# Five norms: loads issued beside them, a first norm fed in eighths, and an add spread over the sweep's last pass

## Chip, cores and metric

One core of a Trainium2 chip. The metric is the device time of one execution in microseconds (us), median of three runs. A profile of one more execution is beside it.

## The reference, cut to what matters

`x` is (4 images, 128 channels, 64, 64) in float32. Two layers follow each other:

```
x = x + mamba_block(norm_over_channels(x))        # a scan over 4096 positions, then a projection
t = tokens(x);  t = t + mixture_of_8_experts(norm(t))
x = x + sweep(norm_over_channels(x))              # below
t = tokens(x);  t = t + spectral_filters(norm(t)) + autoregressive(norm(t))
```

The sweep walks over the image four times: rows downwards, rows upwards, columns to the right, columns to the left. In each step `new = slice + relu(conv1d(previous new, w, b))`, with a kernel of 9 and 128 channels, so the steps of one pass depend on each other in a chain. In the last pass (columns to the left) it starts with column 63 as it stands, makes columns 62 to 1, and leaves column 0 as the pass before made it. What the last pass leaves is added to `x`.

## The kernel before, in words

Channels lie on the 128 partitions; the 16384 tokens (4 images of 4096) lie along the free dimension. Two big tiles are held in SBUF: `wide` (its middle part is called `xh`) and, after the mamba stage, `x_sb` (called `x`). The kernel is a row of stages. Each is a function that opens a block: every engine runs its own list of instructions in it, waits inside are on semaphores, and at the end of the block all engines meet before the next stage begins. So work of two stages never overlaps.

The order of `metaformer` (L1993): `load_consts`, `load_x`, `norm_0`, `load_mamba`, `mamba`, `load_proj`, `norm_m1`, `project`, `norm_t0`, `load_experts`, `experts`, `norm_c1`, `load_sweep`, `choice`, `sweep`, `add`, a clearing of all semaphores with a barrier (`Scope.recycle`), `norm_t1`, `ar`, `turn`, `forward`, `spectral`, `inverse`. In the trace, numbers in tile names are left out: `norm_m1` appears as `norm_m`, `norm_t0` and `norm_t1` as `norm_t`, `norm_c1` as `norm_c`.

`load_stage` (L56) is a stage of SyncE (SP) alone: it issues one DMA for each buffer and waits until all have landed. `load_x` is one DMA of 8 MB in 128 rows of 64 KB; `load_proj` loads the same 8 MB into `x_sb` ahead of four small weights.

`layernorm_stage` (L70) works on 32 tiles of 512 columns, four tiles to a round, eight rounds. For each tile TensorE makes the mean over the partitions (L116), VectorE subtracts it (L192), ScalarE squares (L178); for each round TensorE makes four variances (L126), ScalarE takes the root (L183), TensorE turns it (L137), VectorE inverts (L201), TensorE spreads it (L150) and VectorE multiplies (L210, L212). SP has nothing to do in it. The order is written out by hand, the rounds staggered by two.

`sweep_stage` (L1109) has its state in `run`, two slots of one line for 4 images, and works in two groups of two images. One step of one group: nine matmuls (L1214) into a bank, relu with bias on ScalarE (L1294) into `part`, an add of the line of `xh` on VectorE (L1263, in `finish`) into the other slot of `run`, which the next step's matmuls read, and a copy of the new line back into `xh` on ScalarE (L1297). The groups take turns, so that one group's matmuls run while the other's relu and add are made. Passes 1 and 2 have contiguous lines in `xh`, passes 3 and 4 have lines with a step of 64 elements. Beside it the stage mixes filter matrices and splits them into three bfloat16 parts (`round_high`, `take_high`, `round_mid`, `take_mid`), which SP stores; the last of these, `take_mid(3)` at the end of VectorE's list, is followed by four stores. `add_stage` (L1304) is one VectorE instruction over all 16384 columns.

Of the kernel before, what the change touches and what calls it, by code (L numbers as in the profile page):

```python
# [15 lines left out]
ALU = mybir.AluOpType  # L16
# [4 lines left out]
IMG = 4  # L21
# [45 lines left out]
            sp.wait_ge(moved, 16 * len(pairs))  # L67


def layernorm_stage(nc, tag, consts, src, dst, scale, bias, gamma=None):  # L70

# [10 lines left out]
    with ExitStack() as ctx:  # L84
# [21 lines left out]
        def cols(m):  # L106
            return slice(m * NT, (m + 1) * NT)

        @block.tensor
        def _(pe):  # L110
            def mean(m):
                if m >= GROUP * ROUNDS:
                    return
                if m >= MEANS:
                    pe.wait_ge(centred, m - MEANS + 1)
                nc.tensor.matmul(mean_bank[:, m % MEANS], consts["mean"][:], src[:, cols(m)],  # L116
                                 start=True, stop=True).then_inc(mean_ready, 1)

            def var(r):
                if not 0 <= r < ROUNDS:  # L120
                    return
                pe.wait_ge(squared, GROUP * (r + 1))
                if r:
                    pe.wait_ge(std_ready, r)
                for t in range(GROUP):
                    mm = nc.tensor.matmul(var_bank[32 * t:32 * (t + 1), :], consts["mean"][:, 0:32],  # L126
                                          square[:, r % 2, t], start=True, stop=True)
                mm.then_inc(var_ready, 1)

            def turn(r):  # L130
                if not 0 <= r < ROUNDS:
                    return
                pe.wait_ge(std_ready, r + 1)
                if r:
                    pe.wait_ge(rstd_ready, r)
                for k in range(BLOCK):
                    mm = nc.tensor.transpose(turn_bank[:, k].rearrange("p t c -> p (t c)"),  # L137
                                             deviation[:, r % 2, 128 * k:128 * (k + 1)], consts["ident"][:])
                mm.then_inc(turned, 1)

            def spread_out(r, t):
                if not 0 <= r < ROUNDS:
                    return
                m = GROUP * r + t
                if t == 0:
                    pe.wait_ge(rstd_ready, r + 1)
                if m >= SPREADS:
                    pe.wait_ge(normed, m - SPREADS + 1)
                for k in range(BLOCK):
                    mm = nc.tensor.transpose(spread_bank[:, m % SPREADS, 128 * k:128 * (k + 1)],  # L150
                                             rstd[:, r % 2, k, t:t + 1].to_broadcast([C, C]), consts["ident"][:])
                mm.then_inc(spread, 1)

            for m in range(MEANS):
                mean(m)
            for r in range(STEPS):
                turn(r - 2)
                mean(GROUP * r + MEANS)
                mean(GROUP * r + MEANS + 1)
                spread_out(r - 2, 0)  # L160
                mean(GROUP * r + MEANS + 2)
                spread_out(r - 2, 1)
                var(r - 1)
                spread_out(r - 2, 2)
                mean(GROUP * r + MEANS + 3)
                spread_out(r - 2, 3)
# [939 lines left out]
SPAN = 2 * NT  # L1106


def sweep_stage(nc, tag, w, a, m_all, m_dram):  # L1109
    with ExitStack() as ctx:  # L1110
        s = Scope(nc, ctx, tag)
        run = s.sb("run", [C, 2, IMG, SIDE + 2 * EDGE])
# [17 lines left out]
        rounded_high = s.sem("rounded_high")  # L1130
        rounded_mid = s.sem("rounded_mid")
        high_taken = s.sem("high_taken")
        low_made = s.sem("low_made")
        stored = [s.sem(f"stored{p}") for p in range(3)]
        block = ctx.enter_context(nc.Block())
        view = a.rearrange("c (b h w) -> c b h w", b=IMG, h=SIDE)
        G = IMG // 2

        def slices(axis, at, images=slice(0, IMG)):
# [80 lines left out]

        @block.vector
        def _(dve):
            def take_high(b):

                dve.wait_ge(rounded_high, b + 1)
                if b:
                    dve.wait_ge(low_made, b)
                nc.vector.tensor_tensor(rest[:], mixed[:].rearrange("c u n -> c (u n)"), parts[:, 0],
                                        ALU.subtract).then_inc(high_taken, 1)
# [18 lines left out]
            for k, (axis, d) in enumerate(PASSES):  # L1248
# [10 lines left out]
                def finish(t, slot, at, k=k, axis=axis):  # L1259
                    for g in range(2):  # L1260
# [2 lines left out]
                        nc.vector.tensor_tensor(run[:, 1 - slot, g * G:(g + 1) * G, EDGE:EDGE + SIDE],  # L1263
                                                part[:, g].rearrange("c (b l) -> c b l", b=G),
                                                line(axis, at, g), ALU.add).then_inc(ready, 1)

                each_step(dve, k, finish)
            take_mid(3)

        @block.scalar  # L1270
        def _(act):
# [27 lines left out]

                each_step(act, k, place)  # L1300
            round_mid(3)


def add_stage(nc, tag, x, y):  # L1304

    with ExitStack() as ctx:
        s = Scope(nc, ctx, tag)
        added = s.sem("added")
        block = ctx.enter_context(nc.Block())

        @block.vector
        def _(dve):
            nc.vector.tensor_tensor(x, x, y, ALU.add).then_inc(added, 1)
            dve.wait_ge(added, 1)

QS = 2 * FILTERS
# [667 lines left out]
def metaformer(nc, a, out):  # L1993

    Scope.semaphores = []
    with ExitStack() as ctx:
# [18 lines left out]
        with ExitStack() as held:  # L2015
# [2 lines left out]
            wide = held.enter_context(nc.sbuf_tensor("wide", [C, PAD + TOK + PAD], F32))  # L2018
            xh = wide[:, PAD:PAD + TOK]

            load_stage(nc, "load_x", [(xh, a["x"])])
            layernorm_stage(nc, "norm_0", consts, xh, xh, 1 + 1e-5, 1e-6 * 1e-5)
            with ExitStack() as inner:
                names = ["order", "in", "x_proj", "dt_proj", "out_proj", "sum_sel", "skip_d", "mask", "columns",
                         "a_log", "conv_w"]
                w = buffers(inner, names)
                load_stage(nc, "load_mamba", [(w[n][:], a[n]) for n in names])
                w["x"], w["dt"], w["out"] = w["x_proj"], w["dt_proj"], w["out_proj"]
                w["d"] = w["skip_d"]
                for n, first, count in COLUMNS:  # L2030
# [2 lines left out]
            with ExitStack() as inner:  # L2033
                x = inner.enter_context(nc.sbuf_tensor("x_sb", [C, TOK], F32))
                w = buffers(inner, ["gamma", "beta", "w_p", "b_p"], tag="proj")
                load_stage(nc, "load_proj", [(x[:], a["x"])] + [(w[n][:], a[n]) for n in w])
                layernorm_stage(nc, "norm_m1", consts, xh, xh, 1.0, 1e-5, gamma=w["gamma"][:, 0:1])
                project_stage(nc, "project", w, xh, x)

                layernorm_stage(nc, "norm_t0", consts, x, xh, 1.0, 1e-5)  # L2040
                with ExitStack() as moe:
                    names = ["router", "expert", "bias", "router_b", "index", "ident_b", "pick"]
                    w = buffers(moe, names)
                    load_stage(nc, "load_experts", [(w[n][:], a[n]) for n in names])
                    experts_stage(nc, "experts", consts, w, wide[:, PAD:], x)

                layernorm_stage(nc, "norm_c1", consts, x, xh, 1.0, 1e-6)
                with ExitStack() as ar:
                    names = ["log_weights", "gumbel", "sigma", "segment_of", "m_u_all"]
                    w = buffers(ar, names)  # L2050
# [3 lines left out]
                    with ExitStack() as sweep:  # L2054
                        own = ["sweep", "sweep_b", "branch_of", "filter_of"]
                        sw = dict(small, **buffers(sweep, own))
                        load_stage(nc, "load_sweep", [(w[n][:], a[n]) for n in names] + [(sw[n][:], a[n]) for n in own])
                        choice_stage(nc, "choice", w)
                        sweep_stage(nc, "sweep", sw, xh, a["m_all"], m_dram)
                    add_stage(nc, "add", x[:], xh)  # L2060

                    Scope.recycle(nc)
                    layernorm_stage(nc, "norm_t1", consts, x, xh, 1.0, 1e-5)
                    autoregressive_stage(nc, "ar", w, xh, x)
# [124 lines left out]
```

## Time and profile before

| what | us |
|---|---|
| median of 3 runs | 7915.34 (7914.07 to 7920.69) |
| the profiled execution | 7919.05 |
| its span, first to last instruction | 7916.9 |
| busy: PE, DVE, ACT, POOL | 6425.1, 5296.1, 4337.9, 3614.9 |
| mamba stage, about | 109 to 4396 of the span |
| sweep stage, about | 5065 to 6097 of the span |

PE is TensorE's matmuls, DVE VectorE, ACT ScalarE, POOL GpSimd, SPq the DMA queue of SyncE. The profile's chain of waits followed back from the last instruction covers only the last stage (about 1% of the span), so for the stages before it the order of time (the timeline) is the view to read: since all engines meet between stages, the length of a stage with little work in it stands there as idle time of every engine.

### The profile page before, as it was taken

What the parts mean: (1) busy time and instruction counts of PE and PEld (TensorE: products, weight loads), DVE (VectorE), ACT (ScalarE), POOL (GpSimd) and SP (SyncE); (2) the same over time, 40 slices, a digit from 0 to 9 for tenths busy, and PEclk for the clock granted to TensorE, in tenths of its full rate; (3) what the DMA queues carried; (4) which work ended last, traced back from release to release, by engine and by line L of the source; (5) the groups of instructions that cost most, each with busy time, mean ns of one, the idle gap of its engine ahead of it and who ended that gap; (6) DMA issues with size and microseconds to landing.
All of it is one profiled execution on the core that took longest, in us unless ns stands there. A gap on an engine that the chain in (4) does not pass through costs nothing. (4 is left out here: it accounts for less than half of the span.)

```text
span 7916.9 us, 160020 instructions
## 1 busy us (share of the span) xinstructions
PE 6425.1 (81%) x54519; PEld 4139.6 (52%) x54536; DVE 5296.1 (67%) x6243; ACT 4337.9 (55%) x7436; POOL 3614.9 (46%) x4198
## 2 busy tenths in 40 slices
PE   5777777777777777777777789799998769999996
PEld 2333333333333333333333344599998438888883
DVE  3888888888888888888888578311122336666663
ACT  3777777777777777777777211233333124444441
POOL 0888888888888888888888100000000000000000
PEclk8999898899999988999999999999999979999998
DMA  1111111111111111111111100100000262222226
GB/s 70 57 57 57 57 57 57 57 57 57 57 57 58 57 57 57 57 57 57 57 57 57 59 5 0 39 13 1 15 4 3 95 210 64 64 63 62 64 64 191
DMA packets 303277, 452.93 MB, mean 57 GB/s; under 512 B 32556, under 2 KB 161964, under 8 KB 298428
## 3 DMA queue, kind: packets, MB, share of 16 engines
q1 hardware_dynamic: 265392, 371.36, 14.2%
q10 hardware_dynamic: 37420, 76.33, 2.8%
q8 instruction: 174, 2.85, 0.2%
q14 instruction: 291, 2.38, 0.1%
HBM read 330.15 MB, written 117.47 MB: 57 GB/s over the span
## 5 line engine op out<-in xcount | busy, mean ns | idle before, releaser
L707 DVE TENSOR_TENSOR_SCAN mamba_h<-mamba_decay,mamba_carry,mamba_inject 128x512 f32<-128x512 f32 x2048 | 2471.3, 1258 | 513.7 <-PE mamba_inject L419 287.5
L807 POOL TENSOR_TENSOR mamba_h<-mamba_h,mamba_c_rep 128x512 f32<-128x512 f32 x2048 | 2607.6, 1273 | 160.4
L419 PE MATMUL mamba_inject<-sb_ident,mamba_prod 128*128 128x128 f32 x8200 | 1324.2, 297 | 652.9 <-DVE mamba_h L707 462.1
L598 ACT ACTIVATE mamba_decay<-mamba_dt_rep,sb_a_log 128x512 f32<-128x512 f32 x2052 | 1434.8, 713 | 743.4 <-DMA mamba_dt_rep<-dt_kept 401.4
L419 PEld LDWEIGHTS mamba_inject<-sb_ident,mamba_prod 128*128 128x128 f32 x8200 | 1003.7, 151 | 1511.9 <-DVE mamba_h L707 944.7
L799 POOL TENSOR_TENSOR mamba_carry<-mamba_h,mamba_zero 128x1 f32<-128x1 f32 x2048 | 880.3, 430 | 314.7 <-DVE mamba_h L707 314.3
L1214 PEld LDWEIGHTS sweep_bank<-sweep_run,sb_sweep 128*128 128x128 f32 x9000 | 1005.5, 191 | 4.2 <-DVE sweep_run L1253 2.5
L1214 PE MATMUL sweep_bank<-sweep_run,sb_sweep 128*128 128x128 f32 x9000 | 1006.3, 273 | 0.0
L590 ACT ACTIVATE mamba_prod<-mamba_dtu_t,mamba_b_t 128x256 f32<-128x256 f32 x2056 | 969.2, 496 | 0.0
L1864 ACT ACTIVATE spectral_g<-spectral_g_bank 128x1024 f32<-128x1024 f32 x512 | 524.5, 1024 | 616.2 <-PE spectral_g_bank L1828 616.0
L1847 DVE COPY spectral_g<-spectral_g_bank 128x1024 f32<-128x1024 f32 x512 | 626.9, 1224 | 349.4 <-PE spectral_g_bank L1828 338.5
L698 DVE TENSOR_TENSOR mamba_prod<-mamba_dtu_t,mamba_b_t 128x1024 f32<-128x1024 f32 x514 | 803.6, 1564 | 3.7 <-ACT mamba_dtu_t L580 3.7
L1263 DVE TENSOR_TENSOR sweep_run<-sweep_part,wide 128x128 f32<-128x128 f32 x500 | 168.7, 337 | 829.9 <-ACT sweep_part L1294 829.8
L433 PE MATMUL mamba_y_bank<-mamba_h,sb_sum_sel 128*32 128x512 f32 x4104 | 609.4, 669 | 10.7 <-POOL mamba_h L807 10.6
L1828 PE MATMUL spectral_g_bank<-spectral_phi,m_stack 96*128 96x128 bf16 x8192 | 553.6, 220 | 58.3 <-DMA spectral_phi<-phi_hat 42.9
L1789 PE MATMUL spectral_y_bank<-spectral_g,spectral_x 128*16 128x128 f32 x16640 | 554.8, 274 | 0.9 <-issue 0.9
L1828 PEld LDWEIGHTS spectral_g_bank<-spectral_phi,m_stack 96*128 96x128 bf16 x8192 | 460.3, 98 | 174.2 <-issue 146.7
L371 PE MATMUL mamba_front<-mamba_x_in,sb_conv_w 128*128 128x512 f32 x1056 | 523.6, 619 | 1.8 <-ACT mamba_x_in L515 1.8
L1789 PEld LDWEIGHTS spectral_y_bank<-spectral_g,spectral_x 128*16 128x16 f32 x16640 | 409.4, 96 | 71.1 <-issue 23.4
L1297 ACT ACTIVATE wide<-sweep_run 128x128 f32 x500 | 183.8, 368 | 346.4 <-DVE sweep_run L1263 346.4
L382 PE MATMUL mamba_front<-mamba_x_in,sb_in 128*128 128x512 f32 x130 | 125.9, 1069 | 299.2 <-ACT mamba_u L527 299.2
L1294 ACT ACTIVATE sweep_part<-sweep_bank,sb_sweep_b 128x128 f32<-128x128 f32 x500 | 183.9, 368 | 292.5 <-PE sweep_bank L1214 292.5
(255 smaller groups left out, 6618.3 us busy)
## 6 DMA issues: line engine op xcount, KB each, us to landing
mamba_dt_rep<-dt_kept SPq DMA_DIRECT2D x520, 256.0 KB
mamba_c_rep<-c_kept ACTq DMA_DIRECT2D x259, 256.0 KB
dt_kept<-mamba_dt SPq DMA_DIRECT2D x65, 512.0 KB, 2.8
y_within<-spectral_y SPq DMA_DIRECT2D x264, 64.0 KB, 2.0
spectral_y_t<-y_within SPq DMA_DIRECT2D x66, 256.0 KB, 3.8
yhat<-spectral_z SPq DMA_DIRECT2D x33, 512.0 KB, 2.8
uhat<-forward_shared SPq DMA_DIRECT2D x8, 2048.0 KB, 14.0
spectral_a<-uhat SPq DMA_DIRECT2D x32, 512.0 KB
```

Of the source, the lines that this page charges most:

```text
L419: mm = nc.tensor.transpose(inject[:, n % 3, C * t:C * (t + 1)], prod[:, j % 2, t, k].rearrange("p n c -> p (n c)"), consts["ident"][:])
L433: mm = nc.tensor.matmul(y_bank[32 * k:32 * (k + 1), half], w["sum_sel"][:], h[:, PARTS * (b % 3) + k], start=False, stop=(j == QUADS - 1), ...
L590: nc.scalar.activation(prod[:, j % 2, t, :, part], dtu_by_32[:, t], ACT.Identity, scale=b_t[:, q % 2, t, n:n + 1]).then_inc(prod_act, 1)
L598: nc.scalar.activation(decay[:, n % DECAYS], dt_rep[:, k], ACT.Exp, scale=neg_a[:, n:n + 1]).then_inc(decayed, 1)
L698: nc.vector.tensor_tensor(prod[:, j % 2, :, :, part], dtu_by_32, factor, ALU.mult).then_inc(prod_dve, 1)
L707: nc.vector.tensor_tensor_scan(h[:, PARTS * (b % 3) + k], decay[:, n % DECAYS], inject[:, n % 3], carry[:, v, n:n + 1], ALU.mult, ALU.add) ...
L799: nc.gpsimd.tensor_tensor(carry[:, v, n:n + 1], h[:, PARTS * (n // PARTS % 3) + n % PARTS, NT - 1:NT], zero[:], ALU.add).then_inc(carried, 1)
L807: nc.gpsimd.tensor_tensor(h[:, at], h[:, at], c_rep[:, j], ALU.mult).then_inc(weighed, 1)
L1214: mm = nc.tensor.matmul(bank[:, g, 0:G * SIDE], w["sweep"][:, k, j], run[:, slot, g * G:(g + 1) * G, j:j + SIDE], start=(j == 0), stop=(j ...
L1789: mm = nc.tensor.matmul(y_bank[32 * tile:32 * tile + ROWS, c // 4 % 2, c % 4], x[:, f, first:first + ROWS], g[:, half, part, f], start=(pa ...
L1828: mm = nc.tensor.matmul(g_bank[:, c % 2, e], m_stack[:, h, BUILD * c + e], phi[:, h], start=True, stop=True)
L1847: copy(g[:, h, :, :, BUILD * c:BUILD * (c + 1)].rearrange("d r f e -> d (r f) e"), g_bank[:, c % 2].rearrange("d e r f -> d (r f) e")).the ...
```

## The change

Four load stages go and one shrinks. `layernorm_stage` gets two new arguments. With `from_dram`, SP issues the 8 MB of the input as eight DMAs, each with a semaphore of its own, and TensorE waits for part k before the mean of tile 4k. `also` is a list of loads that SP issues (after the eighths, if there are any) and waits for at the end of its list in that norm. `norm_0` takes the input in eighths and the 11 mamba loads; `norm_m1` the 8 MB into `x_sb`, with the four small weights still loaded in a stage ahead of it; `norm_t0` the seven loads of the experts; `norm_c1` the nine of `choice` and `sweep`. `add_stage` goes: in pass 4 VectorE adds a finished line to `x` (`add_line`, both operands of `x` with a step of 64) right behind the add of `finish` of the same group, one line later than it was made; after the loop it adds line 1 and column 0, and then does `take_mid(3)`.

```diff
-def layernorm_stage(nc, tag, consts, src, dst, scale, bias, gamma=None):
+def layernorm_stage(nc, tag, consts, src, dst, scale, bias, gamma=None, from_dram=None, also=()):
...
+        EIGHTH = GROUP * ROUNDS // 8
+        if from_dram is not None:
+            part_loaded = [s.sem(f"part_loaded{k}") for k in range(8)]
+        also_loaded = s.sem("also_loaded")
+
+        @block.sync
+        def _(sp):
+            if from_dram is not None:
+                for k in range(8):
+                    part = slice(k * EIGHTH * NT, (k + 1) * EIGHTH * NT)
+                    sp.dma_start(src[:, part], from_dram[:, part]).then_inc(part_loaded[k], 16)
+            for to, source in also:
+                sp.dma_start(to, source).then_inc(also_loaded, 16)
+            if also:
+                sp.wait_ge(also_loaded, 16 * len(also))
...
+                if from_dram is not None and m % EIGHTH == 0:
+                    pe.wait_ge(part_loaded[m // EIGHTH], 16)
...
-def sweep_stage(nc, tag, w, a, m_all, m_dram):
+def sweep_stage(nc, tag, w, a, x, m_all, m_dram):
...
+            def add_line(at, slot, g):
+                images = slice(g * G, (g + 1) * G)
+                tile = x_view[:, images, :, bass.ds(at, 1)].rearrange("c b h o -> c b (h o)")
+                nc.vector.tensor_tensor(tile, tile, run[:, slot, images, EDGE:EDGE + SIDE],
+                                        ALU.add).then_inc(summed_x, 1)
...
+                        if k == 3:
+                            dve.wait_ge(ready, made[3] + 2 * t + (g + 1))
+                            add_line(at + 1, slot, g)
...
+            dve.wait_ge(ready, made[3] + 2 * steps[3] + 2)
+            for g in range(2):
+                add_line(1, steps[3] % 2, g)
+            nc.vector.tensor_tensor(x_view[:, :, :, 0], x_view[:, :, :, 0], view[:, :, :, 0],
+                                    ALU.add).then_inc(summed_x, 1)
             take_mid(3)
...
-def add_stage(nc, tag, x, y):
...
-            load_stage(nc, "load_x", [(xh, a["x"])])
-            layernorm_stage(nc, "norm_0", consts, xh, xh, 1 + 1e-5, 1e-6 * 1e-5)
...
-                load_stage(nc, "load_mamba", [(w[n][:], a[n]) for n in names])
+                layernorm_stage(nc, "norm_0", consts, xh, xh, 1 + 1e-5, 1e-6 * 1e-5, from_dram=a["x"],
+                                also=[(w[n][:], a[n]) for n in names])
...
-                load_stage(nc, "load_proj", [(x[:], a["x"])] + [(w[n][:], a[n]) for n in w])
-                layernorm_stage(nc, "norm_m1", consts, xh, xh, 1.0, 1e-5, gamma=w["gamma"][:, 0:1])
+                load_stage(nc, "load_proj", [(w[n][:], a[n]) for n in w])
+                layernorm_stage(nc, "norm_m1", consts, xh, xh, 1.0, 1e-5, gamma=w["gamma"][:, 0:1],
+                                also=[(x[:], a["x"])])
...
-                    load_stage(nc, "load_experts", [(w[n][:], a[n]) for n in names])
+                    layernorm_stage(nc, "norm_t0", consts, x, xh, 1.0, 1e-5,
+                                    also=[(w[n][:], a[n]) for n in names])
...
-                        load_stage(nc, "load_sweep", [(w[n][:], a[n]) for n in names] + [(sw[n][:], a[n]) for n in own])
+                        layernorm_stage(nc, "norm_c1", consts, x, xh, 1.0, 1e-6,
+                                        also=[(w[n][:], a[n]) for n in names] + [(sw[n][:], a[n]) for n in own])
...
-                    add_stage(nc, "add", x[:], xh)
```

## Rows read from the trace of the kernel before

**Rows 1.** Windows, load_proj: stretch, length, busy of five engines, clock, DMA share, GB/s.

```profile
4394.50:4419.10 24.60, 0.00 (x0) 0.01 (x1) 0.00 (x0) 0.00 (x0) 1.26 (x1) 0.58 0.83 344
```

**Rows 2.** Timeline, to mamba's start: start, us, engine, line, operation [idle before <-releaser].

```profile
1.21 0.41 SPq L66 DMA_DIRECT2D sb_mean<-in_mean  x1
3.61 0.33 SPq L66 DMA_DIRECT2D wide<-in_x  x1
25.73 10.73 PE L116 MATMUL norm_mean<-wide,sb_mean 128*128 128x512 f32 x20 [25.73 <-PEq L58]
...
97.78 2.48 DVE L210 TENSOR_TENSOR wide<-wide,norm_spread 128x512 f32<-128x512 f32 x4 [0.74 <-PE norm_spread L150]
109.11 1.71 DVE L732 TENSOR_TENSOR sb_conv_w<-sb_conv_w,sb_in 128x128 f32<-128x128 f32 x8 [8.85 <-PEq L58]
```

**Rows 3.** DMA issues of the whole run: count, KB each, us from issue to landing.

```profile
sweep_raw<-in_m_all SPq DMA_DIRECT2D x4, 2048.0 KB, 7.8
sb_m_u_all<-in_m_u_all SPq DMA_DIRECT2D x1, 768.0 KB, 4.7
wide<-in_x SPq DMA_DIRECT2D x1, 21.7
```

**Rows 4.** Timeline, load_proj and the start of norm_m1.

```profile
4396.09 0.36 SPq L66 DMA_DIRECT2D x_sb<-in_x  x1
4419.13 10.52 PE L116 MATMUL norm_m_mean<-wide,sb_mean 128*128 128x512 f32 x20 [25.50 <-PEq L58]
```

**Rows 5.** Timeline, from project to norm_t0, a boundary without a load stage.

```profile
4527.71 8.82 PE L116 MATMUL norm_t_mean<-x_sb,sb_mean 128*128 128x512 f32 x20 [1.22 <-PEq L833]
4527.74 0.06 DVE L215 MEMSET norm_t_bias<- 128x1 f32 x1 [0.36 <-PEq L833]
```

**Rows 6.** Timeline, end of norm_t0 and start of experts.

```profile
4597.85 2.48 DVE L210 TENSOR_TENSOR wide<-wide,norm_t_spread 128x512 f32<-128x512 f32 x4 [0.74 <-PE norm_t_spread L150]
4606.85 0.27 DVE L1065 MEMSET experts_split<- 128x256 uint32 x1 [6.52 <-PEq L58]
```

**Rows 7.** Timeline, end of norm_c1, load_sweep and start of choice.

```profile
5038.89 2.48 DVE L210 TENSOR_TENSOR wide<-wide,norm_c_spread 128x512 f32<-128x512 f32 x4 [0.74 <-PE norm_c_spread L150]
5044.04 0.33 SPq L66 DMA_DIRECT2D sb_log_weights<-in_log_weights  x1
...
5057.15 0.16 DVE L1373 TENSOR_TENSOR choice_logit<-sb_log_weights,sb_gumbel 128x4 f32<-128x4 f32 x1 [15.77 <-PEq L58]
```

**Rows 8.** Lines, 5085 to 5330 (pass 1; first row), 5845 to 6089 (pass 4).

```profile
L1263 DVE TENSOR_TENSOR sweep_run<-sweep_part,wide 128x128 f32<-128x128 f32 x122 | 35.7, 292 | 209.4 <-ACT sweep_part L1294 209.4
...
L1263 DVE TENSOR_TENSOR sweep_run<-sweep_part,wide 128x128 f32<-128x128 f32 x121 | 46.3, 383 | 196.9 <-ACT sweep_part L1294 196.9
L1297 ACT ACTIVATE wide<-sweep_run 128x128 f32 x122 | 51.8, 424 | 88.5 <-DVE sweep_run L1263 88.5
L1214 PE MATMUL sweep_bank<-sweep_run,sb_sweep 128*128 128x128 f32 x2186 | 244.3, 273 | 0.0
```

**Rows 9.** Timeline, the sweep's end, add, start of norm_t1.

```profile
6089.63 0.38 DVE L1263 TENSOR_TENSOR sweep_run<-sweep_part,wide 128x128 f32<-128x128 f32 x1 [1.63 <-ACT sweep_part L1294]
...
6091.44 1.23 DVE L1236 TENSOR_TENSOR sweep_parts<-sweep_rest,sweep_parts 128x1024 bf16<-128x1024 f32 x1 [1.44 <-ACT sweep_parts L1285]
6096.83 17.23 DVE L1313 TENSOR_TENSOR x_sb<-x_sb,wide 128x16384 f32<-128x16384 f32 x1 [4.17 <-PEq L1110]
6115.82 10.38 PE L116 MATMUL norm_t_mean<-x_sb,sb_mean 128*128 128x512 f32 x20 [26.81 <-PEq L53]
```

**Rows 10.** Timeline, turn: an 8 MB store was issued at 6274.52, small stores behind it.

```profile
6277.15 0.69 DVE L1493 COPY turn_out<-turn_bank 128x512 f32<-128x512 f32 x1 [0.16 <-PE turn_bank L1472]
...
6296.42 0.69 DVE L1493 COPY turn_out<-turn_bank 128x512 f32<-128x512 f32 x1 [16.87 <-DMA turned<-turn_out]
```

**Rows 11.** DMA, 4395 to 4420: all packets of load_proj by size.

```profile
DMA packets 720, 8.46 MB, mean 338 GB/s; under 512 B 464, under 2 KB 592, under 8 KB 592
```

**Rows 12.** Timeline, norm_m1: ScalarE loads the tables of its root.

```profile
4428.48 1.28 ACT L183 ACT_TABLE_LOAD   x1
```

More of the change, by code:

```diff
@@ L1132, in sweep_stage @@
         high_taken = s.sem("high_taken")
+        summed_x = s.sem("summed_x")
         low_made = s.sem("low_made")
@@ L1136, in sweep_stage @@
         view = a.rearrange("c (b h w) -> c b h w", b=IMG, h=SIDE)
+        x_view = x.rearrange("c (b h w) -> c b h w", b=IMG, h=SIDE)
         G = IMG // 2
@@ L1301, in _ @@
             round_mid(3)
-def add_stage(nc, tag, x, y):
[L1306 to L1314, printed above, removed]
 QS = 2 * FILTERS
@@ L2035, in metaformer @@
                 w = buffers(inner, ["gamma", "beta", "w_p", "b_p"], tag="proj")
-                load_stage(nc, "load_proj", [(x[:], a["x"])] + [(w[n][:], a[n]) for n in w])
-                layernorm_stage(nc, "norm_m1", consts, xh, xh, 1.0, 1e-5, gamma=w["gamma"][:, 0:1])
+                load_stage(nc, "load_proj", [(w[n][:], a[n]) for n in w])
+                layernorm_stage(nc, "norm_m1", consts, xh, xh, 1.0, 1e-5, gamma=w["gamma"][:, 0:1],
+                                also=[(x[:], a["x"])])
                 project_stage(nc, "project", w, xh, x)
-                layernorm_stage(nc, "norm_t0", consts, x, xh, 1.0, 1e-5)
                 with ExitStack() as moe:
@@ L2043, in metaformer @@
                     w = buffers(moe, names)
-                    load_stage(nc, "load_experts", [(w[n][:], a[n]) for n in names])
+                    layernorm_stage(nc, "norm_t0", consts, x, xh, 1.0, 1e-5,
+                                    also=[(w[n][:], a[n]) for n in names])
                     experts_stage(nc, "experts", consts, w, wide[:, PAD:], x)
-                layernorm_stage(nc, "norm_c1", consts, x, xh, 1.0, 1e-6)
                 with ExitStack() as ar:
@@ L2056, in metaformer @@
                         sw = dict(small, **buffers(sweep, own))
-                        load_stage(nc, "load_sweep", [(w[n][:], a[n]) for n in names] + [(sw[n][:], a[n]) for n in own])
+                        layernorm_stage(nc, "norm_c1", consts, x, xh, 1.0, 1e-6,
+                                        also=[(w[n][:], a[n]) for n in names] + [(sw[n][:], a[n]) for n in own])
                         choice_stage(nc, "choice", w)
-                        sweep_stage(nc, "sweep", sw, xh, a["m_all"], m_dram)
-                    add_stage(nc, "add", x[:], xh)
+                        sweep_stage(nc, "sweep", sw, xh, x[:], a["m_all"], m_dram)
                     Scope.recycle(nc)
```

## Prediction

> **What bounds the kernel now.** The page comes first: PE is busy 81% of the span, but the long stages (mamba, sweep, spectral) aren't touched in their inner order, and the chain of waits ends within the last stage. So I read the timeline at each boundary that the diff names, looking for stretches in which every engine waits, and checked one with the windows. In load_proj all engines together do one GpSimd instruction in 24.6 us, DMA is at 0.83 and TensorE's clock falls to 0.58 [rows 1]: the time there is a transfer and nothing else. The reader should see the same shape at each load: a late first instruction whose idle time is released by the block end, such as 25.73 us on PE ahead of norm_0 and 8.85 us on DVE ahead of mamba [rows 2], 25.50 on PE ahead of norm_m1 [rows 4], 6.52 on DVE ahead of experts [rows 6], 15.77 on DVE ahead of choice [rows 7]. The add is one 17.23 us DVE instruction with PE idle for 26.81 us around it [rows 9]. The sweep's own bound is PE: in pass 4 its matmuls have 0.0 us of idle time in 244.3 us, about 2.01 us for each of 122 half steps [rows 8].
>
> **The change part by part.** What an ordinary boundary costs I take from project to norm_t0: 0.36 us on DVE [rows 5].
>
> *Input in eighths.* The input is issued at 3.61 and PE starts at 25.73 [rows 2]. A part has 1 MB, between 768 KB (4.7 us to landing) and 2048 KB (7.8 us) [rows 3]; on the line between them 4.7 + 256/1280 x 3.1 = 5.3 us. PE then starts at 3.61 + 5.3 + 0.1 for the semaphore = 9.0, a gain of **16.7 us**, with 14.2 and 17.3 as ends. The added wait stands on PE ahead of the mean of every fourth tile; behind it in PE's list are that round's turns, variances and spreads, so a late part would stop all. The parts come every (21.7 - 7.8)/6 = 2.3 us [rows 3], the last near 25.1. PE needs ten tiles' means, two and a half parts, in 10.73 us [rows 2], that is 4.3 us a part at the start, so only the first part is waited for. That parts land in the order of issue I read from turn: stores issued behind an 8 MB one on SP's queue stood still until it was through, 16.87 us [rows 10].
>
> The Trainium skill gives another price here: DMA: Bandwidth & Descriptors, section Bandwidth, has 6.15 us of engine time for 1 MB, and SBUF — State Buffer adds a fixed 2 us to every transfer. By these a part would land after about 8.2 us (an estimate from those pages), the start would be near 11.9 and the whole gain 2.9 us smaller. The rows speak against it: twice the size took 7.8 us [rows 3].
>
> *Loads of mamba.* The 11 DMAs follow the eighths on the same queue and are in by about 31, long before norm_0 ends. That end was 97.78 + 2.48 = 100.26, mamba's first DVE work 109.11 [rows 2]: 109.11 - 100.26 - 0.36 = **8.5 us**. The stage's head is DVE's list of scalings and memsets, so nothing else is late next.
>
> *load_proj.* Four small loads remain. The first issue stays at 4396.09 [rows 4], the last comes three issues of some 0.47 us later, 4397.5. In load_consts the next stage's first issue came 3.61 - 1.21 = 2.40 us behind the last issue [rows 2]; so norm_m1 starts at 4399.9 instead of 4419.13: **19.2 us** (17 if they take the 4.7 us of the 768 KB load). The 8 MB then need 21.7 us beside a norm of 78 us that does not touch `x_sb`; SP's wait at its end costs nothing.
>
> *Loads of experts.* 4606.85 - (4597.85 + 2.48) - 0.36 = **6.2 us** [rows 6].
>
> *Loads of choice and sweep.* The norm's last DVE work ends at 5041.37, choice starts at 5057.15: 15.8 - 0.36 = **15.4 us** [rows 7]. 2.67 us passed before load_sweep's first issue, against 0.36 at the plain boundary; if that belongs to the norm's end and not to SP it stays, and the gain is 12.7. I take 15.4, since at the other norms no such gap is seen.
>
> *The add.* 17.23 us go, and one boundary of 0.36 [rows 9]. In its place come 62 x 2 + 2 line adds of 128 elements and one of 256. None of them is in the trace. The nearest is the add of `finish`, 0.292 us with contiguous lines and 0.383 with one strided read [rows 8]; `add_line` has a strided read and a strided write. From below it is 0.29; from above the sum of a strided read add and ScalarE's strided copy, 0.383 + 0.424 = 0.81 us. I take 0.45, nearest to the row with one stride. DVE has 196.9/121 = 1.63 us idle ahead of each `finish` [rows 8], which covers both ends. If that cover went, PE would wait only after another 0.75 us or so: from the end of a group's matmuls the relu and the add take about 1.25 us, the other group's matmuls 2.01. The added wait on `ready` is for an instruction DVE itself has done. At the end three line adds and the 256 elements (together about 2.0 us) follow the last `finish`, which ends at 6090.01, and `take_mid` follows them at 6092.0 instead of 6091.44 [rows 9]; its four stores set the stage's end, so 0.5 us is lost (0 to 1.9). Net 17.23 + 0.36 - 0.5 = **17.1 us**.
>
> *Work beside the loads.* A DVE copy took 0.69 us while an 8 MB store was moving and 0.69 after it [rows 10], so I take no slowing of SBUF work, though that was a store and not a load. ScalarE's table loads are 1.28 us each [rows 12], none of them beside a full queue; two in norm_0 and one each in norm_m1 and norm_c1 now will be. The 8 MB go in 128 packets of 64 KB (720 - 592) [rows 11], eight to each of 16 DMA engines, 21.7/8 = 2.7 us each. A table load costs nothing more or one packet more: 0 to 11 us for four; I take 1.
>
> *Clock.* After 1.22 us idle PE made ten means in 8.82 us, after 25.5 us in 10.52 [rows 4, 5]. Idle times shrink to about 6 (norm_m1), 10 (norm_t1) and 3 us (experts), between these; 0 to 1.7 us each, I take 0.
>
> Sum: 16.7 + 8.5 + 19.2 + 6.2 + 15.4 + 17.1 - 1 = 82 us. The profiled execution took 7919.05 (span 7916.9), so 7837 by its own time; it lies 3.7 us above the median, and from the median 7915.3 - 82 gives **7833**.
>
> **Rivals.**
> *Fetches stuck behind the input.* If table loads and code wait for the whole backlog and not for a packet, norm_0's first square waits from about 12 to 25, norm_m1's root from 9 to 22 us after its start, norm_c1's some 5 us: 13 + 13 + 5 = 31 us lost, 7864. For it: stores behind 8 MB waited for all of it [rows 10]; against it: they were on the same queue. The Trainium skill's DMA: Bandwidth & Descriptors, section Queues, rings and completion order, says that a DMA engine takes turns between queues packet by packet; by that the loss is at most the packets counted above. No run here shows it.
>
> *The parts don't come in order.* If the eight copies share the engines evenly, the first lands with the last, and norm_0 starts near 25.4 as before: the 16.7 us stay, 7850. Against it the same row of turn.
>
> *The line add sets the sweep's pace (slower).* From 1.63 + 0.75 = 2.4 us for a line add on, PE waits in each of 124 half steps; above 2.4 + 82/124 = 3.05 us the kernel is slower than before. At 3.3 us it gives 7833 + 0.9 x 124 = 7945. For it: both `x` operands step over 64 elements; against it: no row with a stride goes above 0.43 us.
>
> **How the numbers follow.** The forecast 0.82, fetches 0.07, parts out of order 0.06, line add 0.02, something that eats nearly all of it 0.03. About 0.2% (16 us) can be told from no change; the first three are all faster by more, 0.95; same 0.03; slower 0.02. With the worst ends together the gain is 14.2 + 8.0 + 17 + 5.7 + 12.7 + 15.7 = 73 less 11 for table loads, 62 us or 7853; with the best 17.3 + 8.7 + 19.4 + 6.3 + 15.5 + 17.6 and 5 for the clock, 90 us or 7825. The spread of the runs adds some 3 us: 7822 to 7855, which takes in the second rival.
>
> **What would show it.** norm_0's first mean at 8.3 to 11.4 us and no idle time of PE on a part after that; mamba, norm_m1, experts and choice starting 0.3 to 0.4 us (norm_m1 about 4 us) behind the stage before; the line add near 0.45 us with L1214's idle time still near 0; norm_t1 about 2 us behind the sweep's last landing. The forecast is wrong if the norms come out longer than their 72 to 78 us, or if mamba's or the sweep's own length moves by more than a few us.

## Result and profile after

The kernel after took 7833.72 us (median of 4 runs, 7830.42 to 7836.3), the kernel before, on the same chip, 7914.7 (7913.31 to 7920.69): ratio 0.9897, 95% interval 0.9882 to 0.9912. The profiled execution took 7836.3, its span is 7834.5; 82.4 us of span are gone. The stretches where they went, each from a row of before to the one of after that answers to it:

| stretch | before, us | after, us | gone | predicted |
|---|---|---|---|---|
| span's start to norm_0's first mean [rows 2] | 25.73 | 8.34 | 17.39 | 16.7 |
| norm_0's last VectorE work to mamba's first [rows 2] | 8.85 | 0.33 | 8.5 | 8.5 |
| load_proj's first issue to norm_m1's first mean [rows 4] | 23.04 | 3.88 | 19.16 | 19.2 |
| norm_t0's last VectorE work to experts [rows 6] | 6.52 | 0.40 | 6.12 | 6.2 |
| norm_c1's last VectorE work to choice [rows 7] | 15.78 | 0.32 | 15.46 | 15.4 |
| sweep's last `finish` to norm_t1's first mean, start to start [rows 9] | 26.19 | 11.27 | 14.92 | 17.1 |
| sum | | | 81.6 | 83.1, less 1 |

The lines of the kernel after's timeline at these boundaries, in order of time (start, us, engine, line, operation, [idle before <-what ended it]):

```profile
3.66 4.01 SPq L119 DMA_DIRECT2D wide<-in_x  x8
8.34 10.30 PE L134 MATMUL norm_mean<-wide,sb_mean 128*128 128x512 f32 x20 [8.34 <-DMA wide<-in_x]
9.21 1.67 SPq L121 DMA_DIRECT2D sb_dt_proj<-in_dt_proj  x1
...
15.70 6.21 SPq L121 DMA_DIRECT2D sb_mask<-in_mask  x1
...
80.02 2.48 DVE L228 TENSOR_TENSOR wide<-wide,norm_spread 128x512 f32<-128x512 f32 x4 [0.74 <-PE norm_spread L168]
82.83 1.30 DVE L750 TENSOR_TENSOR sb_conv_w<-sb_conv_w,sb_in 128x128 f32<-128x128 f32 x6 [0.33 <-PEq L84]
...
4371.35 0.36 SPq L66 DMA_DIRECT2D proj_gamma<-in_gamma  x1
...
4375.20 0.33 SPq L121 DMA_DIRECT2D x_sb<-in_x  x1
...
4375.23 9.22 PE L134 MATMUL norm_m_mean<-wide,sb_mean 128*128 128x512 f32 x15 [6.34 <-PEq L58]
...
4385.44 1.28 ACT L201 ACT_TABLE_LOAD   x1
...
4555.11 0.27 DVE L1083 MEMSET experts_split<- 128x256 uint32 x1 [0.40 <-PEq L84]
...
4987.54 0.16 DVE L1387 TENSOR_TENSOR choice_logit<-sb_log_weights,sb_gumbel 128x4 f32<-128x4 f32 x1 [0.32 <-PEq L84]
...
6020.12 0.38 DVE L1290 TENSOR_TENSOR sweep_run<-sweep_part,wide 128x128 f32<-128x128 f32 x1 [1.28 <-ACT sweep_part L1329]
6020.41 1.18 DVE L1247 TENSOR_TENSOR x_sb<-x_sb,sweep_run 128x128 f32 x3
6021.46 0.90 DVE L1301 TENSOR_TENSOR x_sb<-x_sb,wide 128x256 f32<-128x256 f32 x1
...
6022.26 1.25 DVE L1263 TENSOR_TENSOR sweep_parts<-sweep_rest,sweep_parts 128x1024 bf16<-128x1024 f32 x1
...
6031.39 2.90 PE L134 MATMUL norm_t_mean<-x_sb,sb_mean 128*128 128x512 f32 x3 [11.89 <-PEq L53]
6031.42 0.06 DVE L233 MEMSET norm_t_bias<- 128x1 f32 x1 [7.92 <-PEq L53]
```

To see: the twenty first means of norm_0 follow each other without a wait on a later part; mamba, experts and choice begin 0.3 to 0.4 us behind the stage before; `x_sb`'s 8 MB are issued in the same moment in which norm_m1 begins. Of these boundaries the last is now the longest: VectorE waits 7.92 us in it.

The windows of norm_m1 after (stretch, length, busy of PE, PEld, DVE, ACT, POOL, granted clock, DMA share, GB/s), the first two while the 8 MB arrive:

```profile
4375.00:4384.00 9.00, 8.77 (x15) 3.84 (x16) 4.19 (x7) 3.22 (x6) 0.00 (x0) 0.70 0.92 366
4384.00:4396.00 12.00, 10.53 (x48) 4.15 (x46) 5.56 (x9) 5.84 (x9) 0.00 (x0) 1.00 0.98 426
```

And the groups of pass 4 after, 5775 to 6020, as in [rows 8]:

```profile
L1234 PE MATMUL sweep_bank<-sweep_run,sb_sweep 128*128 128x128 f32 x2190 | 244.7, 273 | 0.0
...
L1332 ACT ACTIVATE wide<-sweep_run 128x128 f32 x122 | 52.2, 428 | 88.5 <-DVE sweep_run L1290 88.5
L1247 DVE TENSOR_TENSOR x_sb<-x_sb,sweep_run 128x128 f32 x122 | 51.8, 425 | 0.0
L1290 DVE TENSOR_TENSOR sweep_run<-sweep_part,wide 128x128 f32<-128x128 f32 x122 | 46.7, 383 | 156.8 <-ACT sweep_part L1329 156.8
```

The line add takes 0.425 us, and VectorE's idle time ahead of a `finish` went from 1.63 to 156.8/122 = 1.29 us, less than the add's record, because instructions in a row overlap (above, the line adds' record starts at 6020.41 and that of `finish` ends at 6020.50). PE's idle time stays 0.0.

### The profile page after: what moved, and what is told of

Same layout as the page of the kernel before. It is cut to its first block and busy times, and to the rows that moved or that the text cites. A ratio compares the mean times of both kernels' runs of the same rounds, so it can differ in the third digit from the quotient of the medians.

```text
span 7834.5 us, 160352 instructions
## 1 busy us (share of the span) xinstructions
PE 6422.7 (82%) x54519; PEld 4135.6 (53%) x54536; DVE 5317.6 (68%) x6369; ACT 4335.1 (55%) x7436; POOL 3615.3 (46%) x4198
## 3 DMA queue, kind: packets, MB, share of 16 engines
q14 instruction: 292, 2.39, 0.1%
## 5 line engine op out<-in xcount | busy, mean ns | idle before, releaser
L725 DVE TENSOR_TENSOR_SCAN mamba_h<-mamba_decay,mamba_carry,mamba_inject 128x512 f32<-128x512 f32 x2048 | 2471.0, 1258 | 517.8 <-PE mamba_inject L437 291.5
```

What stands on the lines that cost most here:

```text
L725: nc.vector.tensor_tensor_scan(h[:, PARTS * (b % 3) + k], decay[:, n % DECAYS], inject[:, n % 3], carry[:, v, n:n + 1], ALU.mult, ALU.add) ...
```

## Experiments

**Does the add give what was said, without the loads?** e1 is the kernel before with only the sweep's edits; every load stage stays.

```diff
+                            add_line(at + 1, slot, g)
...
-                    add_stage(nc, "add", x[:], xh)
```

> The kernel before with only the add stage taken out and the line adds put into pass 4; all load stages as before. In the changed kernel the sweep's last VectorE work ends at 6023.51 and norm_t1's first matmul starts at 6031.39, 7.9 us later; from the kernel before I had expected 5.6 us there (4.17 to the add, 1.40 from the add's end less one boundary). Theory A: the 2.3 us more belong to where code pages fall at that place, and shift when the code ahead is of another length; here the step is then 5.6 us or some other value than 7.9, and the gain over the kernel before about 17 us if it is 5.6. Theory B: clearing the semaphores costs these 2.3 us whenever no 17 us add covers them; then it is 7.9 again and the gain is 15 us. Both: line add 0.42 us, no idle time of PE in pass 4. Rival C: the line adds slow the sweep; then the gain is under 12 us.

Measured: 7900.67 us, ratio 0.9981 (0.9971 to 0.9991), a gain of 15 us (7 to 23). The end of its sweep, from the timeline:

```profile
6084.18 0.37 DVE L1272 TENSOR_TENSOR sweep_run<-sweep_part,wide 128x128 f32<-128x128 f32 x1 [1.28 <-ACT sweep_part L1311]
...
6092.76 2.05 PE L116 MATMUL norm_t_mean<-x_sb,sb_mean 128*128 128x512 f32 x2 [9.19 <-PEq L53]
6092.78 0.06 DVE L215 MEMSET norm_t_bias<- 128x1 f32 x1 [5.23 <-PEq L53]
```

From the last `finish` to the first mean 8.58 us, so 17.6 gone where the prediction had 17.1 and the kernel after 14.9. The same edit gives 2.7 us more here: the loss lies not in the add but in what VectorE waits for behind it, 5.23 us against 7.92.

**What are the eighths worth?** e2 issues the input as one DMA, still inside norm_0; e3 puts the 11 mamba loads ahead of the eighths.

```diff
-        EIGHTH = GROUP * ROUNDS // 8
+        PARTS_OF_X = 1
+        EIGHTH = GROUP * ROUNDS // PARTS_OF_X
...
-                for k in range(8):
+                for k in range(PARTS_OF_X):
```

> The changed kernel with the input as one DMA inside norm_0 instead of eight. Theory: the eighths alone are worth the distance from the first part's landing to the last one's, so norm_0's first mean starts at about 25.5 instead of 8.34 and the time is 17 us above the changed kernel, about 7851. Rival: what counts is only that the load shares the norm's block (no block boundary, weights beside it); then it is within 3 us of 7834.

```diff
+            for to, source in also:
+                sp.dma_start(to, source).then_inc(also_loaded, 16)
             if from_dram is not None:
                 for k in range(8):
...
-            for to, source in also:
-                sp.dma_start(to, source).then_inc(also_loaded, 16)
```

> The changed kernel with mamba's 11 loads issued ahead of the eight parts. Theory (one queue, served in order of issue): 11 issues of 0.47 us put the first part's issue at about 8.9 and its landing at about 13.5, norm_0's first mean starts 5 us later than 8.34 and the time is about 7839. Rival (parts and other loads share the DMA engines without order): the start moves by less than 2 us, 7834 to 7836.

Measured: e2 7855.49 us (ratio 0.9927, 0.9910 to 0.9943), e3 7844.64 (0.9909, 0.9893 to 0.9926). The timelines, of e2

```profile
25.32 11.25 PE L135 MATMUL norm_mean<-wide,sb_mean 128*128 128x512 f32 x20 [25.32 <-DMA wide<-in_x]
...
6048.42 0.06 DVE L234 MEMSET norm_t_bias<- 128x1 f32 x1 [10.12 <-PEq L53]
```

and of e3:

```profile
8.57 3.92 SPq L121 DMA_DIRECT2D wide<-in_x  x8
...
14.41 5.87 PE L134 MATMUL norm_mean<-wide,sb_mean 128*128 128x512 f32 x7 [14.41 <-DMA wide<-in_x]
```

In e2 the start goes back to 25.32, 16.98 us, and 2.2 more are lost at the sweep's end: 19.2 us, where the medians are 21.8 apart (the two profiled executions only 11.3, as other stages, mamba by 4.8 us, are shorter in that of e2). So the 16.7 us belong to the parts. That they come in the order of issue shows in the kernel after: the first lands 4.6 us behind its issue, the last 18.3, and no mean but the first waits for one. In e3 each small DMA ahead of the parts costs its issue, about 0.47 us, and the first part lands 5.84 us behind its own issue instead of 4.68: 6.07 us in all, where 5 were expected. The other 5 us of e3 are spread over many stages, at most 1.7 us in one, and not accounted for.

**What is the wait behind the sweep?** e4 moves the clearing of the semaphores from the sweep's end to ahead of norm_c1.

```diff
+                Scope.recycle(nc)
...
-                    Scope.recycle(nc)
```

> The changed kernel with the clearing of the semaphores moved from behind the sweep to the end of experts, ahead of norm_c1. Theory A (the 2.3 us at the sweep's end belong to the place of the code): the sweep's end to norm_t1 falls from 7.9 to about 4.5 us, experts to norm_c1 rises from 0.32 to about 1.8 us, net 1 to 2 us faster, about 7832. Theory B (the clearing itself costs some 3.5 us wherever nothing covers it): experts to norm_c1 rises to about 3.7 us, net nothing, 7834.

Measured: 7834.05 us (0.9897, 0.9880 to 0.9913), no difference that can be told. Its timeline:

```profile
4918.75 0.06 DVE L233 MEMSET norm_c_bias<- 128x1 f32 x1 [1.42 <-PEq L53]
...
6033.69 0.06 DVE L233 MEMSET norm_t_bias<- 128x1 f32 x1 [4.03 <-PEq L1128]
```

At its new place the clearing makes the boundary 1.1 us longer (0.35 to 1.42; theory A had 1.8 us there, theory B 3.7), and behind the sweep 4.03 us remain. So the clearing is a small part. What the rest is shows from the landing of the stores on. VectorE's wait begins while the sweep's last four stores are still on their way; the last one is issued here (the kernel after, e1, e4) and lands 1.7 us later:

```profile
6025.22 0.42 SPq L1194 DMA_DIRECT2D m_parts<-sweep_parts  x1
...
6089.28 0.43 SPq L1176 DMA_DIRECT2D m_parts<-sweep_parts  x1
...
6031.40 0.43 SPq L1194 DMA_DIRECT2D m_parts<-sweep_parts  x1
```

From that landing to norm_t1's first matmul it takes 0.5 us in e4 (and in e7, e8 and e12, which clear at the same place), 1.8 us in e1 (and in e9), and 4.5 us in the kernel after (4.3 to 4.6 in e2, e3, e5, e6, e10 and e11). The DMA view, from the sweep's last VectorE work to norm_t1's start in 40 slices (busy share in tenths), of the kernel after (6023.5 to 6031.4), then of e1 (6087.5 to 6092.8) and e4 (6029.6 to 6033.7):

```profile
DMA  4472915639193570000000000000010000000000
q14 instruction: 1, 0.01, 0.4%
...
DMA  9247717932771592269159400000000000000010
...
DMA  9425592079525593065920993156930000000000
```

Behind the stores the kernel after has one packet of the kind "instruction", 2.06 us ahead of the matmul. Every kernel of its group has one there, 1.9 to 2.2 us ahead; in e1 it comes only 0.2 us ahead, and e4, e7, e8, e9 and e12 have none. So about 0.5 us are the plain boundary, 1.2 to 1.3 us the clearing, and 2.5 to 2.8 us go with the packet. In e2 (10.12 us) two more such packets come before the last store is issued.

The Trainium skill, Runtime: NRT & Kernel Launch, section Instruction fetch mechanics, says that a sequencer fetches its next block of instructions over a DMA queue of its own and mostly hides it. The trace agrees with the queue (q14) and, at this boundary, not with the hiding: it is 2.5 to 2.8 us longer where such a packet stands in it. That the packet causes the wait, and doesn't only go with it, was not tried by itself.

**From which price on does the line add slow the sweep?** e5 and e6 add the line four and seven more times (`EXTRA`), into an unused tile.

```diff
                             add_line(at + 1, slot, g)
...
+                            for e in range(EXTRA):
+                                nc.vector.tensor_tensor(spare[:, g, :, :, e], tile,
+                                                        run[:, slot, images, EDGE:EDGE + SIDE], ALU.add)
```

> The changed kernel with four more adds behind each line add of the loop in pass 4 (strided read of the same line of x, strided write into a spare tile that nothing reads; the output stays). A line add took 0.425 us, 0.39 in a row, so VectorE's work behind each add of the step becomes about 2.0 us, a half step 2.0 + 0.38 = 2.4 us of VectorE time. My prediction put the point from which PE waits at 2.4 us of added work (1.63 us idle plus 0.75 us of slack in the chain). Theory A (that sum): no change, 7834, PE without idle time in pass 4. Theory B (the slack is used up once and not in every step, so VectorE's own 2.01 us per half step is the bound, and 1.63 us is the point): about 0.35 us more in each of 124 half steps, 43 us, 7877.

> As the run before, with seven more adds: 3.1 us behind each add of the step. Theory A: 0.7 us over the 2.4, 124 times, 87 us: 7921. Theory B: 3.1 + 0.37 - 2.01 = 1.45 us over, 124 times, 180 us: 8014.

Measured: e5 7838.47 us (0.9893, 0.9876 to 0.9909), the same as the kernel after; e6 7927.95 (one run). The groups of 5860 to 5980 in e5

```profile
L1236 PE MATMUL sweep_bank<-sweep_run,sb_sweep 128*128 128x128 f32 x1077 | 120.4, 273 | 0.0
...
L1292 DVE TENSOR_TENSOR sweep_run<-sweep_part,wide 128x128 f32<-128x128 f32 x60 | 23.0, 383 | 3.0
```

and in e6:

```profile
L1236 PE MATMUL sweep_bank<-sweep_run,sb_sweep 128*128 128x128 f32 x804 | 101.7, 279 | 18.9 <-DVE sweep_run L1292 18.9
L1301 DVE TENSOR_TENSOR sweep_spare<-x_sb,sweep_run 128x128 f32<-128x128 f32 x312 | 97.0, 383 | 0.0
...
L1292 DVE TENSOR_TENSOR sweep_run<-sweep_part,wide 128x128 f32<-128x128 f32 x44 | 15.6, 354 | 0.0
```

By its time e5 fits theory A (7834 us) and not B (7877), and e6 comes near A's 7921 and not B's 8014. By the traces the mechanism is B's all the same, and both theories priced an add too high. A half step (one step of one group) has 18 matmul records, two for each of its nine matmuls, so e5 keeps 120/(1077/18) = 2.01 us and e6 needs 120/(804/18) = 2.69. In e6 VectorE has no idle time left: nine adds in 2.69 us, 0.30 each, though the records show 0.35 to 0.42 and the theories took 0.39. At 0.30 the eight adds behind `finish` are 2.39 us. By A's sum that slows nothing; by B's it is 2.69 - 2.01 = 0.68 us in each half step, 84 us over 124, and e6's sweep stage is 87 us longer than that of the kernel after. e5 still has 3.0/60 = 0.05 us of idle time. So the pace goes over to VectorE as soon as its own 2.01 us are full, at about 2.39 - 0.68 = 1.7 us of added work and not at the 2.4 us of the prediction: the 0.75 us that a single late `finish` may have are no gain for a queue that is late in every step.

**More of the same.** e7 takes five further waits off the path: the constants are loaded in norm_0 (no load_consts) with the input in ten parts, the first of one tile; the projection's four weights and the inverse matrix beside norm_0; the sweep's first 2 MB beside norm_c1; `x_kept` stored image by image beside ar instead of in turn; the clearing as in e4.

```diff
-        EIGHTH = GROUP * ROUNDS // 8
+        BOUNDS = [0, 1, 2] + list(range(4, GROUP * ROUNDS + 1, 4))
...
-                                also=[(w[n][:], a[n]) for n in names])
+                                also=[(w[n][:], a[n]) for n in names] + [(proj[n][:], a[n]) for n in proj]
+                                + [(inverse[:], a["inverse"])],
+                                first=[(consts[n][:], a[n]) for n in ("mean", "ident")])
...
+            for b in range(IMG):
+                sp.wait_ge(added, 4 + TILES * (b + 1))
+                sp.dma_start(x_dram[:, b * LEN:(b + 1) * LEN], x[:, b * LEN:(b + 1) * LEN]).then_inc(x_stored, 16)
```

> The changed kernel with the same step taken further: the two constants are loaded in norm_0 ahead of the input and the first eighth comes as tiles 0, 1 and 2 to 3; project's four weights and the inverse's matrix are loaded beside norm_0; the sweep's first 2 MB of filters beside norm_c1; x is stored image by image beside the autoregressive stage instead of ahead of the small stores of turn; the semaphores are cleared ahead of norm_c1. Theory (exposed transfers add up): norm_0's first mean at 4.3 instead of 8.34 (4.0 us), no stage of small loads ahead of norm_m1 (3.5), sweep's first matmul 2 us behind the stage's start instead of 8.5 (6.5), turn without the 16.9 us behind the 8 MB store but with some 5 us behind the last image's 2 MB (12), no load ahead of inverse (2): 28 us, about 7806. Rival: a transfer beside a stage costs that stage what it saves (the autoregressive stage, norm_c1 and the last mamba steps get longer): less than half of it, 7820 or more.

Measured: 7849.88 us (0.9910, 0.9894 to 0.9927), 16 us above the kernel after where 28 below were expected. From norm_m1's first mean on it was 22.8 us shorter (3436.5 against 3459.3), as meant; but mamba, whose code is untouched, took 66.41 us a tile instead of 65.73 (first to last store of `dt_kept`, 64 tiles). Five runs tell why. e8 is e7 without the two early buffers (projection weights, inverse matrix); e9 is the kernel after with only these two; e10 and e11 are the kernel after with unused buffers, never loaded, that move mamba's tiles by 864 and by 768 bytes; e12 is e7 with 32 bytes more, so that they move by 896. The edit of e11:

```diff
+            held.enter_context(nc.sbuf_tensor("spacer", [C, 192], F32))
```

> This is e7_more_beside without two of its edits: the projection's weights and the inverse matrix are loaded in stages of their own again, as in the kernel after, so that mamba's tiles lie at the addresses that they have in the kernel after. In e7 one of mamba's tiles took 66.41 us in the mean of 64 (after: 65.73), 43 us over the stage, while all that follows norm_m1's first matmul took 3436.5 us (after: 3459.3). Theory A, the place of mamba's tiles in SBUF costs those 43 us: mamba goes back to 65.7 us a tile, the 22.8 us behind norm_m1 stay, and 3.0 us are won at norm_0's start (first mean at 4.9 + 0.4 us instead of 8.34): 7834 - 25.8 = 7808 us (7800 to 7818). Theory B, what slows mamba is another of e7's edits (the constants and ten parts ahead of norm_0, the place of the code): mamba stays at 66.4 us a tile, and the time is 7808 + 43 = 7851 us (7843 to 7858). Theory C, the pace of mamba differs from run to run by that much: a value between, without relation to the edits, 7808 to 7851 us.

> The kernel after with only the two edits that e8 leaves out: the projection's four weights and the inverse matrix have their buffers from the start on and are loaded beside norm_0; load_proj and load_inverse go. By itself that saves load_proj's 3.9 us (norm_m1's first mean 3.88 us after the stage's first issue, 4371.35 to 4375.23 us in the kernel after) and what load_inverse costs at the end (next to nothing in e7, whose stretch from forward's start on was not shorter). Theory A (mamba's tiles moved in SBUF): 66.4 us a tile, + 43 us, 7834 - 4 + 43 = 7873 us (7862 to 7880). Theory B (another edit of e7 slows mamba): 65.7 us a tile, 7834 - 4 = 7830 us (7824 to 7836). Theory C (chance): between these, 7830 to 7873 us, and not in step with e8.

> The kernel after with nothing changed but unused buffers of the sizes that e9 allocates early, never loaded or read: mamba's tiles lie 864 bytes per partition further on, as in e9 (mamba_h at 189472 instead of 188608), which is a multiple of 32 but not of 64; load_proj and load_inverse stay. Theory A1, the tiles' place to a multiple of 64 bytes matters: mamba at 66.4 us a tile, 7834 + 43 = 7877 us (7866 to 7885). Theory A2, any other place in SBUF costs that: the same 7877 us, and e11 as well. Theory A3, not the place but e9's five more loads beside norm_0, or the code without load_proj, slowed mamba: 65.7 us a tile, 7834 us (7828 to 7839).

> The kernel after with one unused buffer of 768 bytes per partition ahead of mamba's: its tiles move by nearly as much as in e10, but by a multiple of 64 bytes (mamba_h at 189376). Theory A1 (multiple of 64): 65.7 us a tile, 7834 us (7828 to 7839). Theory A2 (any other place): 66.4 us a tile, 7877 us. Theory A3: 7834 us, with e10 at 7834 us too.

> e7_more_beside with one unused buffer of 32 bytes per partition ahead of the projection's weights, so that mamba's tiles lie at multiples of 64 bytes again (mamba_h at 189504) with all of e7's loads kept beside other work. Theory A1 (multiple of 64): mamba at 65.7 to 65.8 us a tile, so e7's 7849.9 less 64 x 0.65 = 42 us: 7808 us (7798 to 7820), that is e8's 7817 less load_proj's 4 us within the spread. If the place were not the cause in e7: 7850 us.

| kernel | mamba's tiles moved by, bytes | us a tile | us | ratio, interval |
|---|---|---|---|---|
| after | 0 | 65.73 | 7833.72 | 0.9897, 0.9882 to 0.9912 |
| e8 | 0 | 65.75 | 7817.14 | 0.9877, 0.9860 to 0.9893 |
| e11 | 768 | 65.82 | 7844.7 | 0.9893, 0.9876 to 0.9909 |
| e12 | 896 | 65.93 | 7815.5 | 0.9859, 0.9841 to 0.9877 |
| e7 | 864 | 66.41 | 7849.88 | 0.9910, 0.9894 to 0.9927 |
| e9 | 864 | 66.39 | 7874.97 | 0.9944, 0.9928 to 0.9961 |
| e10 | 864 | 66.34 | 7879.46 | 0.9939, 0.9922 to 0.9956 |

The place alone does it: e10 has no other edit. (In e7, e9, e10 and e12 `wide` and the constants move too, by 256 bytes; e12 shows that this is not it.) All fourteen profiles agree: mamba's stage took 4325 to 4329 us in the three kernels at 864 and 4278 to 4298 in the eleven others. 768 and 896 are multiples of 64, 864 only of 32; but both are multiples of 128 too, and 864 is the only slow place that was tried, so which multiple counts is not shown. That place costs 31 to 44 us (0.48 to 0.68 us on each of 64 tiles), more than any single edit of the change brought. (Ratios compare, since the kernel before took 7927.5 us on the chip of e10 and e11 and 7915 to 7922 on those of the others; so e11's 7844.7, above the 7839 of its theory, is no loss.) The first and last of the stores, from e10's and then e11's timeline:

```profile
130.72 0.39 SPq L362 DMA_DIRECT2D dt_kept<-mamba_dt  x1
...
4376.30 0.36 SPq L362 DMA_DIRECT2D dt_kept<-mamba_dt  x1
```

```profile
130.68 0.39 SPq L362 DMA_DIRECT2D dt_kept<-mamba_dt  x1
...
4343.28 0.36 SPq L362 DMA_DIRECT2D dt_kept<-mamba_dt  x1
```

Which operation pays is open. The scan, 1258 ns, is the same in all. What grows is idle time: that of GpSimd ahead of the small instruction that keeps a scan's last column for the next one, here from the pages of the kernel after, e11, e10 and e9:

```profile
L817 POOL TENSOR_TENSOR mamba_carry<-mamba_h,mamba_zero 128x1 f32<-128x1 f32 x2048 | 880.0, 430 | 315.3 <-DVE mamba_h L725 314.7
...
L817 POOL TENSOR_TENSOR mamba_carry<-mamba_h,mamba_zero 128x1 f32<-128x1 f32 x2048 | 879.9, 430 | 326.6 <-DVE mamba_h L725 325.8
...
L817 POOL TENSOR_TENSOR mamba_carry<-mamba_h,mamba_zero 128x1 f32<-128x1 f32 x2048 | 885.6, 432 | 358.7 <-DVE mamba_h L725 358.2
...
L817 POOL TENSOR_TENSOR mamba_carry<-mamba_h,mamba_zero 128x1 f32<-128x1 f32 x2048 | 875.6, 428 | 362.0 <-DVE mamba_h L725 361.4
```

It is 359 to 362 us in the three kernels at 864 and 312 to 333 in the eleven others; VectorE's ahead of the scan is 552 to 558 against 509 to 539, and the granted clock over the stage 0.890 to 0.895 against 0.898 to 0.906. Each may be cause or effect. ScalarE's wait for a copy that is read back from DRAM (`mamba_decay` for `mamba_dt_rep`, 200 to 4300) does not go with the place: 402.9 us in e10 and 368.0 in e11, but 376.9 in e9 and 397.0 in e1.

e8 and e12 lie 0.2% and 0.4% of the time before below the kernel after; e12's interval lies clear of that kernel's, e8's does not, so only e12 is shown to be faster.

## Why the prediction was right

The forecast was 7833, the median 7833.72, with 82.4 us of span gone for 82. The mechanism came as written, a wait gone at each boundary; that the sum is right to 1 us is in part luck. Runs of the one kernel lie up to 6 us apart, the misses (0.7 us more at the eighths, 1 more beside the loads, 2.2 less at the add) nearly cancel, and stages that the change does not touch moved by about 2 us either way (forward 111.8 us for 109.9, inverse 102.6 for 104.8).

*Input in eighths:* right, 17.39 for 16.7. The part landed 4.6 us behind its issue, less than the 5.3 interpolated from two other transfers. The Trainium skill's two figures, 6.15 us (DMA: Bandwidth & Descriptors, section Bandwidth, of transfers issued from GpSimd) and a fixed 2 us (SBUF — State Buffer, section The DMA setup-cost knee), would by the prediction's estimate have made the start 3.5 us later than it was; the trace does not agree with their sum here. e2 shows that the parts made this gain, and the second rival, parts out of order, is out.

*The four loads:* right to 0.1 us each. The 2.67 us that passed before load_sweep's first issue went with the stage: choice starts 0.32 us behind the norm.

*Work beside the loads:* better than the 1 us allowed. norm_m1 took 76.7 us, for 78.4 before, while 366 to 426 GB/s arrived, norm_0 74.2 for 74.5, and mamba's own length stayed (4285.7 for 4284.5), so neither sign of a wrong forecast came. The first rival, fetches stuck behind the input, is out: beside the 8 MB of norm_m1 a packet of instructions was served on another queue at 4381.73, 15 us before the 8 MB were in. The DMA view of 4381 to 4384:

```profile
q1 hardware_dynamic: 18, 1.18, 91.7%
q8 instruction: 1, 0.02, 2.0%
```

The Trainium skill's DMA: Bandwidth & Descriptors, section Queues, rings and completion order, has engines take turns between queues by packet, and the trace agrees, with this one packet. A table load took 1.28 us beside a queue at 0.92 to 0.98, as without it [rows 12], but that is no test: no packet of another queue goes with it.

*The add:* the step that was off. The line add was sized well (0.425 us for 0.45, no wait of PE), and the sweep's own pace did not change: from choice's start to the last `finish` 1032.58 us against 1032.48. But 14.92 us came where 17.1 were written, since the boundary behind it grew: [rows 9] have 4.17 us ahead of the add and 1.76 behind it, 5.6 without the 0.36 that were to go, and the one boundary of after has 7.92. Where no packet of instructions stands in the way, the sum holds: e9, without one, has 5.44, and e1, with one only at the very end, 5.23. The sign that the prediction gave, norm_t1 about 2 us behind the sweep's last landing, came in e1 and e9 (1.8 us) and not in the kernel after (4.5). The prediction carried a boundary over as if it were a property of the stage; e1, e2 and e4 show it at 5.2, 10.1 and 4.0 us.

*Clock:* 0 was right as a sum only. Experts gained 2.4 us: its first matmuls came after 3.07 us of idle time instead of 9.19, and the granted clock of its first 10 us was 0.64 instead of 0.50, which is the lower level, 1.2 GHz. norm_t1 and ar lost 2.3: norm_t1's first mean came after 11.89 us of idle time, and the granted clock of ar's first 10 us was 0.83 instead of 1.00, the level of 2.4 GHz. The change of level came out with either sign.

*The slower rival:* rightly unlikely, wrongly priced. e6 shows the sweep waiting at 2.39 us of added work, where the prediction saw only its beginning. With 82/124 = 0.66 us more for each half step the whole gain is gone near 1.7 + 0.66 = 2.4 us, not 3.05; e6, which lies there, took 7927.95 us against 7916.96 before on the same chip.

## What to carry to other kernels

Where all engines meet between stages, look in the timeline for stretches in which only a DMA runs, and issue it one stage earlier: the gains of the four loads could be read to 0.1 us from the rows before. Size added work on an engine by its idle time in a whole period, not by the slack of one late step. After any edit that allocates a buffer, compare the length of the stages that were not touched: here buffers of an unlucky size ahead of one cost up to half of what the change had won.

## What was not expected of the hardware

SP was held while it issued: behind the 8 MB in eighths, a small load's issue took 6.21 us (`sb_mask`, 15.70), three others 1.67 to 2.11, against 0.43 in e3's order. Here nobody waited for them. Tiles moved by 864 bytes slowed a stage by 0.7 to 1.0%, moved by 768 or 896 not, with no instruction visibly longer. Boundaries with no load between them took anything from 0.3 to 10 us: the one behind the sweep, with 3.4 us of stores still on their way in the kernel after, was 2.5 to 2.8 us longer where a packet of instructions stood in it.
